# Masking half of the attention weights after the exponential: GpSimd products in place of mask matmuls

## The chip, the cores and the metric

The kernel runs on one core of a Trainium2 chip. The metric is the device time of one execution in microseconds; of the kernel before there are three runs, and a trace of one more execution, taken by the hardware profiler. The engines are called PE (TensorE, matmuls; PEld is its weight load), DVE (VectorE), ACT (ScalarE), POOL (GpSimd) and SP (SyncE, which issues the DMAs).

## The reference

Input: x of 16 batches x 512 nodes x 256 features, one adjacency matrix of 512 x 512 (about 2% of its entries are not zero), and weights. What is computed, for each batch:

```
h  = layernorm(x + (D^-1/2 adj D^-1/2) (x W_gcn) + b_gcn)
q, k, v = h W_qkv                      # 8 heads of 32
s  = q k^T / sqrt(32);  s = -inf where adj == 0
a  = softmax(s) v;  o = a W_proj + b_proj
out = layernorm(h + o + layernorm(o) * gamma + beta)
```

Everything is in f32 from outside. Inside, most matmuls run on values that are split in a high and a low part (hi, lo), with three products for one.

## The kernel before

All 16 batches pass through a software pipeline. One round of it (the function step, once on each engine) has 16 slots, here called steps 0 to 15, and works on several batches at once: the attention of batch i, the first layer and the projections for q, k, v of the batches that follow, the output projection and the last normalisations of those before. Batches 0 to 3 are unrolled, batches 4 to 13 run in a hardware loop of five iterations with two batches each, and the rest is unrolled again. The order on each engine is written out by hand: in a step each engine goes through its list, and semaphores with counted values tie the engines together.

Attention does its scores twice. The first time (score, L426) a tile of 128 queries x 512 keys is computed; DVE adds a mask of -1e30 and takes the row's maximum (mask_and_max, L746), and ACT takes the exponential with a row sum (exp_row, L572). From maximum and sum comes c, a number for each query, which is carried into two spare rows of q_stack by DMA (load_c), so that the second scores come out normalised.

The second time (score_t, L446 and L449) the tile is transposed: 128 keys x 512 queries, one for each head and each of four key tiles m = 0 to 3. Here the mask is a matmul of its own: the identity times negmask_t[:, m] (-1e30 where adj is zero) goes into the PSUM bank with start=True, and the product of k_stack and q_stack is added to it. ACT takes the exponential from the bank into pt (exp_t, L564). Then weigh (L462) multiplies pt by v for four heads.

A unit u is one key tile for two heads. Sixteen units make a batch: u = 0 to 7 for the first group of four heads, 8 to 15 for the second, and the key tile of a unit is m = u // 2 % 4. Units 0 to 3 are done in steps 12 to 15, units 4 to 15 in steps 0 to 11 of the next round; so units 8 to 11 fall in steps 4 to 7. The weighing of a key tile stands in the odd step that is two after its last unit.

Rings tie PE and ACT closely: three PSUM banks for the second scores (a score waits for the exponential three before it), two banks for the first scores (a score waits for the row maximum two tiles earlier), four pt buffers of two tiles each (an exponential waits for the weighing of the unit four before it), and four buffers for neg_s.

Other names that matter below: split_x makes x_hi and x_lo (L687, L689, in steps 1, 3, 5, 6); yt_lo_part (L693, in step 4) makes the low part of the transposed layer output, and project (L399) runs on PE after it; queries_keys (L294) leaves its sum for qk_hi (L530 on ACT) and qk_lo (L708 on DVE); newton (L768 to L773, in steps 2, 7, 15) finishes an inverse root from small tiles of 128x4. GpSimd has, after some preparation (L899), only add_beta (L909), two sums of 128x512 a batch in steps 10 and 12, each of which waits for the residual L824 of two batches earlier.

## Time and profile before

| what | value |
|---|---|
| median of 3 runs | 1001.67 us (1000.72 to 1004.8) |
| the profiled execution's own time | 1000.82 us |
| its span | 999.0 us |
| PE busy | 907.8 us, 91% |
| ACT busy | 781.6 us, 78% |
| DVE busy | 735.3 us, 74% |
| POOL busy | 57.0 us, 6% |
| mean granted clock of TensorE | 0.978 |
| mask matmul L446 | 512 of 128x512, bf16 |

The busy time of an engine counts each instant once, but a matmul is listed with its whole duration, which overlaps that of the next: 390 ns for one mask matmul, while matmuls in a row start about 0.23 us apart. The trace lacks some matmul records (436 of the 512 mask matmuls are there). The chain of work is followed back from the last instruction, at each step to what released it; an engine's share of the chain says how much of the span it decided. "Issue" is time in which an engine waited for nothing that the profile shows.

### The profile page before, as it was taken

The numbers are of one execution on the slowest core, as the hardware profiler recorded it, in microseconds if no ns is written. First come the engines' busy times: TensorE is split into PE (matmuls) and PEld (weight loads), VectorE is DVE, ScalarE is ACT, GpSimd is POOL, SyncE is SP. The second block draws the span as 40 slices with busy tenths as digits, with TensorE's granted clock in tenths as the row PEclk, the third lists the DMA queues.
The fourth block names the chain that finished last, engine by engine and source line by source line (L and its number), as shares of the span: only waits on it lengthen the run. The fifth ranks groups of instructions, "written<-read, shape, count | busy, mean of one in ns | idle before, by whom it ended". The sixth has DMA issues, their size and how long they took to land.

```text
span 999.0 us, 17937 instructions
## 1 busy us (share of the span) xinstructions
PE 907.8 (91%) x4852; PEld 575.1 (58%) x4928; DVE 735.3 (74%) x2332; ACT 781.6 (78%) x1933; POOL 57.0 (6%) x53
## 2 busy tenths in 40 slices
PE   2677899999999999899999999999998999999883
PEld 2565656556565656556665665657565665655441
DVE  7437675787878787687877788787877778787856
ACT  2115898888889888888879888788979888899971
POOL 6001000010000101010000101000010101000100
PEclk9976999999999999999999999999999999999997
DMA  4084916255564526346552626455452634555001
GB/s 123 22 105 64 125 37 88 39 79 82 75 96 66 75 64 88 65 64 95 74 97 44 88 51 87 74 75 95 65 75 56 88 70 64 86 65 86 2 22 42
DMA packets 48797, 71.40 MB, mean 71 GB/s; under 512 B 4992, under 2 KB 23360, under 8 KB 48704
## 3 DMA queue, kind: packets, MB, share of 16 engines
q1 hardware_dynamic: 48704, 70.47, 46.5%
q14 instruction: 73, 0.60, 0.3%
q8 instruction: 20, 0.33, 0.2%
HBM read 11.21 MB, written 8.39 MB: 20 GB/s over the span
## 4 chain that ended last, share of the span: by engine, by line
PE 65%; ACT 10%; DVE 8%; issue 6%; DMA 1%; ACTq 0%; DVEq 0%; SPq 0%
PE ps L294 19%; PE ps L449 10%; PE ps L462 10%; PE ps L426 8%; PE ps L325 8%; PE ps L446 7%; ACT neg_s L572 5%; ACT pt L564 3%; DVE neg_s L746 2%; PE ps L399 1%; DVE y L789 1%; DVE yt_lo L693 1%; PE ps L338 1%; DVE stats L753 1%; ACT yt_hi L520 1%
## 5 line engine op out<-in xcount | busy, mean ns | idle before, releaser
L746 DVE CUSTOM_DVE_ANT_0 neg_s<-ps,negmask 128x512 f32<-128x512 f32 x512 | 332.3, 686 | 124.2 <-issue 80.4
L572 ACT ACTIVATE neg_s<-neg_s,neg_max 128x512 f32<-128x512 f32 x512 | 369.4, 724 | 47.6 <-DVE neg_max L746 31.4
L564 ACT ACTIVATE pt<-ps 128x512 f32<-128x512 f32 x512 | 275.8, 596 | 10.1 <-PE ps L449 10.1
L449 PE MATMUL ps<-q_stack,k_stack 98*128 98x512 f32 x512 | 270.9, 583 | 2.6 <-DMA q_stack<-c_rows 2.6
L446 PE MATMUL ps<-negmask_t,ident_b 128*128 128x512 bf16 x436 | 169.9, 390 | 15.2 <-ACT pt L564 15.1
L426 PE MATMUL ps<-k_stack,q_stack 96*128 96x512 f32 x512 | 169.6, 408 | 6.2 <-DVE neg_max L746 5.8
L462 PE MATMUL ps<-pt,v 128*32 128x512 f32 x1024 | 136.2, 604 | 0.0
L446 PEld LDWEIGHTS ps<-negmask_t,ident_b 128*128 128x128 bf16 x512 | 49.4, 96 | 132.1 <-issue 85.2
L426 PEld LDWEIGHTS ps<-k_stack,q_stack 96*128 96x128 f32 x512 | 98.1, 192 | 35.5 <-DVE neg_max L746 15.4
L449 PEld LDWEIGHTS ps<-q_stack,k_stack 98*128 98x128 f32 x512 | 102.5, 200 | 3.5 <-DMA q_stack<-c_rows 3.0
L572 ACT ACTIVATION_READ_ACCUMULATOR neg_s<-neg_s,neg_max 128x1 f32 x512 | 101.8, 199 | 0.0
L909 POOL TENSOR_TENSOR yb<-y,beta 128x512 f32<-128x512 f32 x32 | 41.3, 1294 | 884.6 <-DVE res L824 821.2
L708 DVE SCALAR_TENSOR_TENSOR stage_lo<-ps,stage_hi 128x512 fp32r<-128x512 f32 x64 | 44.3, 692 | 47.8 <-ACT stage_hi L530 47.3
L530 ACT ACTIVATE stage_hi<-ps 128x512 fp32r<-128x512 f32 x64 | 38.3, 598 | 42.6 <-PE ps L294 35.4
L325 PE MATMUL ps<-at_hi,x_hi 128*128 128x512 f32 x128 | 54.7, 428 | 11.0 <-DVE x_lo L689 11.0
L294 PE MATMUL ps<-yt_hi,wq_hi 128*128 128x512 f32 x128 | 55.1, 430 | 1.6 <-DVE yt_lo L693 1.4
L325 PE MATMUL ps<-at_lo,x_hi 128*128 128x512 f32 x128 | 51.7, 404 | 0.0
L294 PE MATMUL ps<-yt_hi,wq_lo 128*128 128x512 f32 x128 | 51.6, 403 | 0.0
L294 PE MATMUL ps<-yt_lo,wq_hi 128*128 128x512 f32 x128 | 51.6, 403 | 0.0
L325 PE MATMUL ps<-at_hi,x_lo 128*128 128x512 f32 x128 | 51.4, 401 | 0.0
L325 PEld LDWEIGHTS ps<-at_hi,x_hi 128*128 128x128 f32 x128 | 25.0, 196 | 38.4 <-issue 29.4
L462 PEld LDWEIGHTS ps<-pt,v 128*32 128x32 f32 x1024 | 20.2, 108 | 44.7 <-issue 42.7
(106 smaller groups left out, 1463.9 us busy)
## 6 DMA issues: line engine op xcount, KB each, us to landing
q_stack<-stage_hi SPq DMA_DIRECT2D x64, 256.0 KB, 6.9
k_stack<-stage_hi SPq DMA_DIRECT2D x64, 256.0 KB, 8.0
x_raw<-in_x SPq DMA_DIRECT2D x32, 256.0 KB, 2.8
q_stack<-stage_lo SPq DMA_DIRECT2D x32, 256.0 KB, 5.6
k_stack<-stage_lo SPq DMA_DIRECT2D x32, 256.0 KB, 9.7
out<-res SPq DMA_DIRECT2D x16, 512.0 KB, 3.2
pt<-in_adj SPq DMA_DIRECT2D x1, 1024.0 KB, 5.6
q_stack<-c_rows SPq DMA_DIRECT2D x64, 8.0 KB, 1.9
```

The costliest lines, as they stand in the source:

```text
L294: last = nc.tensor.matmul(dst, a, b, start=first and n == 0, stop=n == len(terms) - 1)
L325: last = nc.tensor.matmul(ps[:, misc_bank(c), :], p, q, start=half == 0 and n == 0, stop=half == 1 and n == len(terms) - 1)
L426: nc.tensor.matmul(ps[:, SA + turn % 2, :], q_stack[parity(b)][0:KS, g * J + j, t * P:(t + 1) * P], k_stack[parity(b)][0:KS, g * J + j, :] ...
L446: nc.tensor.matmul(ps[:, bank, :], ident_b[:, :], negmask_t[:, m, :], start=True, stop=False)
L449: nc.tensor.matmul(ps[:, bank, :], k_stack[parity(b)][0:KC, h, m * P:(m + 1) * P], q_stack[parity(b)][0:KC, h, :], start=False, stop=True) ...
L462: last = nc.tensor.matmul(ps[j * HD:(j + 1) * HD, AV, :], v[:, parity(b), m, h * HD:(h + 1) * HD], pt[:, u % PT_RING, j % 2, :], start=m = ...
L530: nc.scalar.activation(stage_hi[:, which, :], ps[:, misc_bank(2 * g + which), :], ACT.Copy, scale=(SCALE, 1.0)[which]).then_inc(qk_hi_set, 1)
L564: nc.scalar.activation(pt[:, u % PT_RING, n, :], ps[:, st_bank(u, n)[0], :], ACT.Exp).then_inc(p_exp, 1)
L572: nc.scalar.activation(neg_s[:, k % MS_RING, :], neg_s[:, k % MS_RING, :], ACT.Exp, bias=neg_max[:, parity(b), col], scale=-1.0, accum_out ...
L708: nc.vector.scalar_tensor_tensor(stage_lo[:, which, :], ps[:, misc_bank(2 * g + which), :], (SCALE, 1.0)[which], stage_hi[:, which, :].bit ...
L746: nc.vector.tensor_tensor_reduce(out=neg_s[:, k % MS_RING, :], in0=ps[:, SA + (k if k < 4 else k + 1 if k < 20 else k + 2) % 2, :], in1=ne ...
L909: nc.gpsimd.tensor_tensor(yb[:, parity(b), tiles, :], y[:, parity(b), tiles, :], beta[:, :].unsqueeze(1).to_broadcast([P, 2, D]), ALU.add) ...
```

## The change

For the key tiles m = 0 and 1 the mask matmul goes; the product of k_stack and q_stack opens the bank itself (start=True). The exponential of these tiles is taken unmasked. Then GpSimd multiplies the tile in place by keep_t, which is 1 where adj is not zero and 0 elsewhere. Both operands are read as int32, so the bits of the exponential are kept or set to zero. The weighing of m = 0 and 1 waits for a new semaphore, p_masked, where it waited for p_exp. For m = 2 and 3 nothing changes. The mask negmask_t is halved, keep_t has four bytes an entry for two key tiles.

```diff
+        keep_t = sb("keep_t", [P, T // 2, N], i32)
-        negmask_t = sb("negmask_t", [P, T, N], bf16)
+        negmask_t = sb("negmask_t", [P, T // 2, N], bf16)
...
-                        nc.tensor.matmul(ps[:, bank, :], ident_b[:, :], negmask_t[:, m, :], start=True, stop=False)
+                        if m >= T // 2:
+                            nc.tensor.matmul(ps[:, bank, :], ident_b[:, :], negmask_t[:, m - T // 2, :], start=True, stop=False)
...
-                                         q_stack[parity(b)][0:KC, h, :], start=False, stop=True).then_inc(st_made, 1)
+                                         q_stack[parity(b)][0:KC, h, :], start=m < T // 2, stop=True).then_inc(st_made, 1)
...
-                    pe.wait_ge(p_exp, upto(2 * UNITS, b, 2 * (g * 2 * T + 2 * m + 2)))
+                    if m < T // 2:
+                        pe.wait_ge(p_masked, upto(UNITS, b, 2 * (g * T + 2 * m + 2)))
+                    else:
+                        pe.wait_ge(p_exp, upto(2 * UNITS, b, 2 * (g * 2 * T + 2 * m + 2)))
...
-            nc.vector.tensor_scalar(negmask_t[:, :, :], ps[:, 0:4, :], 0.0, NEG, ALU.is_equal, ALU.mult)
+            nc.vector.tensor_scalar(keep_t[:, :, :], ps[:, 0:T // 2, :], 0.0, None, ALU.not_equal)
+            nc.vector.tensor_scalar(negmask_t[:, :, :], ps[:, T // 2:T, :], 0.0, NEG, ALU.is_equal, ALU.mult)
...
+            def mask(b, u):
+
+                m = u // 2 % T
+                if live(b) and m < T // 2:
+                    for n in range(2):
+                        pool.wait_ge(p_exp, upto(2 * UNITS, b, 2 * u + n + 1))
+                        tile = pt[:, u % PT_RING, n, :].bitcast(i32)
+                        nc.gpsimd.tensor_tensor(tile, tile, keep_t[:, m, :], ALU.mult).then_inc(p_masked, 1)
...
             def step(i):
                 for s in range(SLOTS):
+                    mask(*unit_of_slot(i, s))
                     if s in (10, 12):
                         add_beta(i, s // 2 - 5)
```

The instructions move on two engines. On PE, in the part ahead of the loop, step 7 of a round (unit 11, the weighing of m = 0 of the second group of heads, then the aggregation of a later batch) reads before the change:

```order
L446 MATMUL ps<-negmask_t,ident_b 128x512 [waits p_exp]
L449 MATMUL ps<-q_stack,k_stack 128x512
L446 MATMUL ps<-negmask_t,ident_b 128x512 [waits p_exp]
L449 MATMUL ps<-q_stack,k_stack 128x512
L426 MATMUL ps<-k_stack,q_stack 128x512 [waits row_max] x2
L462 MATMUL ps<-pt,v 32x512 [waits p_exp,v_set,ot_lo_set]
L462 MATMUL ps<-pt,v 32x512 x3
L325 MATMUL ps<-at_hi,x_hi 128x512 [waits x_split,qk_lo_set]
```

And the same step after it:

```order
L451 MATMUL ps<-q_stack,k_stack 128x512 [waits p_exp] x2
L427 MATMUL ps<-k_stack,q_stack 128x512 [waits row_max] x2
L467 MATMUL ps<-pt,v 32x512 [waits p_masked,v_set,ot_lo_set]
L467 MATMUL ps<-pt,v 32x512 x3
L326 MATMUL ps<-at_hi,x_hi 128x512 [waits x_split,qk_lo_set]
```

The two mask matmuls are gone, the waits for the bank stand at the product itself, and the weighing waits for p_masked. On GpSimd, ahead of the loop, what stood after the preparation was only the sums with beta of four batches, two each:

```order
L909 TENSOR_TENSOR yb<-y,beta 128x512 [waits y_set,consts_made]
L909 TENSOR_TENSOR yb<-y,beta 128x512
L909 TENSOR_TENSOR yb<-y,beta 128x512 [waits y_set]
L909 TENSOR_TENSOR yb<-y,beta 128x512
L909 TENSOR_TENSOR yb<-y,beta 128x512 [waits ln2_step,y_set]
L909 TENSOR_TENSOR yb<-y,beta 128x512 [waits ln2_step]
```

Now the products (L915) stand between them, each with a wait for its exponential:

```order
L924 TENSOR_TENSOR yb<-y,beta 128x512 [waits y_set,consts_made]
L915 TENSOR_TENSOR pt<-pt,keep_t 128x512 [waits p_exp] x2
L924 TENSOR_TENSOR yb<-y,beta 128x512
L915 TENSOR_TENSOR pt<-pt,keep_t 128x512 [waits p_exp] x14
L924 TENSOR_TENSOR yb<-y,beta 128x512 [waits y_set]
L915 TENSOR_TENSOR pt<-pt,keep_t 128x512 [waits p_exp] x2
L924 TENSOR_TENSOR yb<-y,beta 128x512
```

The second sum with beta of a batch now comes behind the two products of unit 0; of the other 14, six belong to steps 13 to 15 and eight to steps 4 to 7 of the next round.

## Rows read from the trace of the kernel before

**Rows 1.** The page: each engine's busy us (share of the span) and xinstructions.
```profile
PE 907.8 (91%) x4852; PEld 575.1 (58%) x4928; DVE 735.3 (74%) x2332; ACT 781.6 (78%) x1933; POOL 57.0 (6%) x53
```

**Rows 2.** The page: the chain that ended last, by engine and by line.
```profile
PE 65%; ACT 10%; DVE 8%; issue 6%; DMA 1%; ACTq 0%; DVEq 0%; SPq 0%
PE ps L294 19%; PE ps L449 10%; PE ps L462 10%; PE ps L426 8%; PE ps L325 8%; PE ps L446 7%; ACT neg_s L572 5%; ACT pt L564 3%; DVE neg_s L746 2%; PE ps L399 1%; DVE y L789 1%; DVE yt_lo L693 1%; PE ps L338 1%; DVE stats L753 1%; ACT yt_hi L520 1%
```

**Rows 3.** Stretches: us, busy us of each engine (xinstructions), PEclk, DMA, GB/s.
```profile
441.00:555.50 114.50, 110.45 (x605) 70.03 (x614) 89.22 (x290) 96.53 (x240) 5.14 (x4) 1.00 0.50 75
...
894.00:945.00 51.00, 47.06 (x245) 25.06 (x248) 39.26 (x127) 48.00 (x121) 3.85 (x3) 1.00 0.34 49
```

**Rows 4.** The chain in order of time, 497 to 612: start us, us, what.
```profile
506.55 0.23 PE ps L446
...
511.81 0.59 ACT ot_hi L555
...
517.27 3.89 issue
...
534.79 0.69 DVE yt_lo L693
535.53 0.39 PE ps L399
...
569.78 0.23 PE ps L446
```

**Rows 5.** POOL's timeline: start us, us, instruction, idle before it and its releaser.
```profile
497.52 1.29 POOL L909 TENSOR_TENSOR yb<-y,beta 128x512 f32<-128x512 f32 x1 [48.84 <-DVE res L824]
...
611.88 1.29 POOL L909 TENSOR_TENSOR yb<-y,beta 128x512 f32<-128x512 f32 x1 [48.84 <-DVE res L824]
```

**Rows 6.** POOL by form: xcount, busy us, mean ns of one, idle before.
```profile
L909 POOL TENSOR_TENSOR yb<-y,beta 128x512 f32<-128x512 f32 x32 | 41.3, 1294 | 884.6 <-DVE res L824 821.2 <-DVE y L789 63.4
...
L899 POOL TENSOR_TENSOR wq_lo<-y,wq_hi 128x128 fp32r<-128x128 f32 x8 | 4.9, 645 | 4.6 <-ACT wq_hi L509 4.6
```

**Rows 7.** Timeline of step 6 to 7, ACT and PE.
```profile
541.57 0.60 ACT L530 ACTIVATE stage_hi<-ps 128x512 fp32r<-128x512 f32 x1 [1.09 <-PE ps L294]
...
543.62 1.08 ACT L564 ACTIVATE pt<-ps 128x512 f32<-128x512 f32 x2
...
544.53 0.10 PEld L446 LDWEIGHTS ps<-negmask_t,ident_b 128*128 128x128 bf16 x1 [0.25 <-ACT pt L564]
```

**Rows 8.** Timeline: exponentials of units 8 and 11, and the weighing after unit 11.
```profile
535.36 1.08 ACT L564 ACTIVATE pt<-ps 128x512 f32<-128x512 f32 x2
...
546.49 1.09 ACT L564 ACTIVATE pt<-ps 128x512 f32<-128x512 f32 x2
...
552.31 1.06 PE L462 MATMUL ps<-pt,v 128*32 128x512 f32 x8
```

**Rows 9.** Filling phase, POOL beside DVE; then two lines of DVE, ns min/median/max.
```profile
48.34 2.68 POOL L909 TENSOR_TENSOR yb<-y,beta 128x512 f32<-128x512 f32 x2 [27.05 <-DVE y L789]
...
48.43 1.45 DVE L689 TENSOR_TENSOR x_lo<-x_raw,x_hi 128x256 fp32r<-128x256 f32 x1
...
L689 DVE TENSOR_TENSOR x_lo<-x_raw,x_hi x64: 424/426/1454, 25.2 to 829.8; 128x256 fp32r<-128x256 f32 x64
...
L746 DVE CUSTOM_DVE_ANT_0 neg_s<-ps,negmask x512: 669/686/694, 78.5 to 953.9; 128x512 f32<-128x512 f32 x171
```

**Rows 10.** Timeline of DVE in steps 5 to 8.
```profile
541.70 0.43 DVE L689 TENSOR_TENSOR x_lo<-x_raw,x_hi 128x256 fp32r<-128x256 f32 x1
...
545.93 0.69 DVE L708 SCALAR_TENSOR_TENSOR stage_lo<-ps,stage_hi 128x512 fp32r<-128x512 f32 x1 [0.56 <-ACT stage_hi L530]
...
549.50 0.69 DVE L746 CUSTOM_DVE_ANT_0 neg_s<-ps,negmask 128x512 f32<-128x512 f32 x1 [1.20 <-PE ps L426]
```

More of the change, by code:

```diff
@@ L6, in gcn_attention_resnorm_kernel @@
 def gcn_attention_resnorm_kernel(nc: bass.Bass, x, adj, w_gcn, b_gcn, w_qkv, w_proj, b_proj, ln_gamma, ln_beta, out):
-    f32, f32r, bf16 = mybir.dt.float32, mybir.dt.float32r, mybir.dt.bfloat16
+    f32, f32r, bf16, i32 = mybir.dt.float32, mybir.dt.float32r, mybir.dt.bfloat16, mybir.dt.int32
     ALU, ACT, AX = mybir.AluOpType, mybir.ActivationFunctionType, mybir.AxisListType
@@ L163, in gcn_attention_resnorm_kernel @@
             sem(n) for n in ("row_max", "c_step", "c_rows_set", "ln1_step", "y_set", "ln2_step", "res_set"))
-        yb_set = sem("yb_set")
+        yb_set, p_masked = sem("yb_set"), sem("p_masked")
         block = ctx.enter_context(nc.Block())
```

## The prediction

> **What bounds the kernel now.** I read the engines' shares of the span first [rows 1]: PE is busy 91%, ACT 78%, and GpSimd (POOL) 6%, so the engine that gets the new work is nearly empty, and the one that loses work is the fullest. A busy share alone does not say what a removed instruction is worth, so the chain that ended last came next [rows 2]: PE makes 65% of it, ACT 10%, DVE 8%, and the mask matmul L446 alone 7%, which is 70 us of the 999. Then the stretches [rows 3]: in one loop iteration in the middle (two batches, 114.5 us) PE is busy 110.5 us, DVE 89.2, ACT 96.5. These busy times hold the overlap of neighbours (a matmul of 0.39 us starts 0.23 us after the one before it), so PE is close to its limit but not at it.
>
> Where it is not, the chain in order of time tells [rows 4]. From step 5 of a batch to the end of step 13 it runs on PE alone, with 0.23 us for a mask matmul. In the batch that ends a loop iteration it leaves PE at 511.81 for ACT, stays on ACT through steps 14 and 15, then comes a gap of 3.89 us that no wait explains (the program's loop begins anew there: ACT and DVE stand still), and it returns to PE only at 535.53, behind the DVE remainder of step 4. In the other batch of the iteration the chain stays on PE through steps 14, 15, 0 and 1 as well; the mask matmul at 569.78 is one of its step 14.
>
> **What the change takes away.** Each batch loses 16 of its 32 mask matmuls: two in each of steps 4 to 7 (units 8 to 11) and two in each of steps 12 to 15 (units 0 to 3). That is 256 in all; at 0.23 us each [rows 4] 58.9 us, the most that the change can give by way of PE. Step by step I credit less:
> - Step 4, two matmuls: nothing. PE stands there for the remainder yt_lo before L399 [rows 4], and these matmuls are ahead of that wait.
> - Steps 5 to 7, six matmuls, 1.38 us: not all of it. In step 7 the second score needs a bank that the first exponential of step 6 empties [rows 7]. ACT gets its work of step 6 when PE ends the sums of step 5 (L530 waited 1.09 us for them) and ends that exponential at about 544.2 (two take 1.08 us from 543.62, so one 0.54 to 0.6); the second mask matmul of step 7 starts at 544.53, behind a wait of 0.25 us for it. Only step 5's 0.46 moves ACT forward. PE could be there 1.15 us sooner with the mask matmuls of steps 5, 6 and the first of step 7 gone, but the bank comes only about 0.5 us sooner; the seventh's own 0.23 is then also saved. I take 0.72 us.
> - Steps 12 and 13, four matmuls: 0.92 us whole. PE carries the chain there, as the mask matmul at 506.55 in step 13 shows.
> - Steps 14 and 15, four matmuls: 0.92 us in a batch where PE keeps the chain, nothing in the batch that ends a loop iteration, where ACT has it until the gap.
>
> A pair of batches gains 0.72 + 0.92 and 0.72 + 0.92 + 0.92, together 4.2 us of the 114.4 from 497.52 to 611.88 [rows 5]. Five iterations: 21.0 us. Four batches ahead of the loop, without its gap, gain 4 x 2.56 = 10.2, of which I take 9, since the first overlaps the filling of the pipeline. The last two batches have fewer sums on PE and ACT is busy 48.0 of 51 us there [rows 3]: 1 us for both. Sum: 31 us.
>
> **What it adds.** GpSimd gets 256 products, 16 in a batch, in runs of eight over four steps. No row shows an integer product; the nearest is the f32 sum of the same 128x512 on the same engine, 1.29 us [rows 6]. The far bound is the strided 128x128 difference there, 645 ns, four times over for 512 columns: 2.58 us. I take 1.29, which is the same shape, two SBUF operands and the same engine; a shorter product could give nothing, since it is not on the path at 1.29. Then eight take 10.3 us. The first exponential of units 8 to 11 is in at about 535.95 (0.59 after 535.36), the last pair starts at 546.49, and the weighing that needs units 10 and 11 stands at 552.31 [rows 8]. Unit 11's two products start near 547.1 and end near 549.7, 2.6 us ahead of it; less the 0.7 that PE gains by then, about 1.9 us are left. Units 8 and 9, which come first in their run, have more. Behind the waiting product on GpSimd's queue stand only further products and the two sums with beta; the second of these now comes after unit 0's products, and its reader, the residual L824, comes two batches later. What PE's longer wait (for the product, not the exponential) would hold back is everything behind the weighing on its queue, and ACT by the ring of four pt buffers. I cost it at nothing; if the cover goes, it costs microsecond for microsecond.
>
> The products also meet DVE. In the filling phase two sums with beta lie at 48.34 to 51.02, and the DVE difference x_lo, which reads two SBUF tiles, began at 48.43 and took 1.45 us, where its median is 0.426 [rows 9]: it was held by 1.03 us, about until the first sum ended. Operations with one operand in PSUM are not stretched: L746, which ran beside many of these sums, lies between 669 and 694 ns in all 512. So the four places are x_lo in steps 5 and 6 and the short chains of two-tile products behind L768 in steps 7 and 15. In step 5 x_lo starts at 541.70 [rows 10], when unit 9's second product, by the same counting, is nearly over, so 0.3 us. In step 6 a hold of up to 1.03 meets 0.56 us in which DVE waits anyway, and in step 7 the next maximum waits 1.20 us for PE [rows 10]; part of this cover goes as PE gets faster. Bounds: nothing (a hold shortens no operation) and 4 x 1.03 = 4.1 us a batch. I take 0.4, nearer the covered end, since behind two of the four DVE stands idle and a third comes late in its product; over 14 batches 6 us.
>
> By the Trainium skill, SBUF — State Buffer, section "SBUF: two separate sides", a VectorE operation with two SBUF inputs and a GpSimd operation that reads SBUF exclude each other for the whole instruction, and the later one fully blocks. The trace agrees, with 1.45 us against 0.426; the first rival below is this rule with no cover at all.
>
> The one pass that made negmask_t becomes two over half the columns each, once, ahead of the loop: I cost the second start at nothing beside the rounding. **Sum:** the profiled execution's own time 1000.82 less 31 plus 6 is 976 us; that time is 0.85 below the median of the runs, 1001.67, which changes nothing here.
>
> **The rivals.**
> 1. *DVE is held and PE waits for its maxima.* One mechanism: every one of the four holds costs its 1.03 us on the path, because a score waits for the maximum two tiles earlier and PE, now faster, has no slack left. 4.1 us x 14 = 58: 1000.8 - 31 + 58 = 1028. It decides from 2.2 us a batch on (31 / 14), so two uncovered holds make it even. For it: the 1.45 us row. Against it: the idle 0.56 and 1.20. Slower: 0.08; half of it, which ends within 0.5%: 0.09.
> 2. *The integer product is slow.* At 2.58 us eight take 20.6 us from 535.95, against 552.31 for the weighing: 4.3 us late in each half, 8.6 a batch, times 14 to 15: about 125 us, so 1125. The point is 16.4 / 8 = 2.0 us a product, 1.9 with PE's gain. For it: nothing but that no row shows an integer product. Against it: 1.29 us for the sum. Chance 0.08.
> 3. *ACT is the next bound at once.* Steps 5 to 7 then give nothing and 12 to 15 alone count: 31 - 10 = 21, less 6 gives 986, with another step or two lost up to 996. For it: 96.5 of 114.5 us busy, and the tie in step 7. Chance of 988 to 996: 0.12.
> 4. *PE gives it all back.* No hold, step 7's wait dissolves as ACT also moves forward, steps 14 and 15 count in every batch: up to 58.9, so 942; between 940 and 962: 0.13.
>
> **How the numbers follow.** My case, 962 to 988, has 0.50; its ends are the bank of step 7 free or not, and the holds between none and half. Faster by over 0.5% (about what a measurement of this kernel can tell from no change) is my case and rivals 3 and 4: 0.75. Within 0.5%, 996.7 to 1006.7: 0.09. Slower: 0.08 + 0.08 = 0.16. From 955 to 1003 lie my case, rival 3, somewhat over half of rival 4 and most of the even case, 0.8 in all. The likeliest alone: 962 to 988.
>
> **What would show it.** Right: the pair of batches falls from 114.4 to about 110.7; the products are 1.3 us each and PE waits for p_masked nowhere for long; PE's idle time grows little while ACT's and DVE's share rises; in step 7 the second score waits for ACT more than 0.25 us. Wrong in the products' price: a mean near 2 us or more, and the weighing of m = 1 waiting for GpSimd. Wrong in the holds: x_lo or the L768 chain at over 1 us in most batches, with PE's score L427 waiting for the maximum behind them. Wrong in PE's credit: the gap between 0.23 times 256 and the gain lying in other steps than 4, 7, 14 and 15.

## The result: the change is slower, not faster

| | before | after |
|---|---|---|
| median | 1001.19 us (999.68 to 1004.8, 6 runs) | 1008.99 us (1007.74 to 1011.62, 6 runs) |
| ratio | | 1.0073, 95% interval 1.0051 to 1.0095 |
| profiled execution, own time | 1000.82 us | 1007.74 us |
| its span | 999.0 us | 1005.9 us |
| mean granted clock of TensorE | 0.978 | 0.953 |

The forecast was 976 us, with 955 to 1003 as the range. The kernel became 7.8 us (0.7%) slower, and lies outside the range.

These lines of the page of the changed kernel answer to [rows 1, 2]: busy time of each engine, the chain by engine, and the groups of the product and of the weighing that waits for it (busy us, mean ns, idle before it and its releaser).

```profile
PE 882.9 (88%) x4672; PEld 563.4 (56%) x4672; DVE 817.9 (81%) x2333; ACT 786.9 (78%) x1933; POOL 381.3 (38%) x309
...
PE 50%; DVE 18%; issue 10%; ACT 9%; POOL 1%; DVEq 1%; DMA 1%; ACTq 0%; POOLq 0%; SPq 0%
...
L915 POOL TENSOR_TENSOR pt<-pt,keep_t 128x512 int32<-128x512 int32 x256 | 325.7, 1295 | 472.6 <-ACT pt L569 472.6
...
L467 PE MATMUL ps<-pt,v 128*32 128x512 f32 x1024 | 141.8, 627 | 1.9 <-POOL pt L915 1.9
```

PE has 25 us less busy time, so work did leave it. DVE, which gets no new work but one small pass ahead of the loop, is busy 82.6 us longer, and its share of the chain goes from 8% to 18%, while PE's falls from 65% to 50%. The product costs 1.295 us, and PE's matmuls waited for it once, for 1.9 us. So neither the price of a product nor the wait for it explains the loss; DVE and the "issue" share (6% before, 10% now) are the two places to look.

The two stretches of [rows 3], in the changed kernel (the same columns):

```profile
441.00:555.50 114.50, 105.39 (x573) 67.52 (x575) 97.94 (x284) 96.20 (x238) 45.80 (x36) 0.99 0.50 75
...
894.00:945.00 51.00, 44.43 (x213) 24.25 (x213) 40.05 (x115) 43.56 (x111) 22.53 (x18) 0.90 0.27 42
```

In the middle DVE went from 89.2 to 97.9 us and ACT stayed as it was. Near the end the clock fell from 1.00 to 0.90, and every engine but POOL does less in the same 51 us, so that stretch got longer.

The first sums with beta of three batches, as in [rows 5]:

```profile
491.12 1.29 POOL L924 TENSOR_TENSOR yb<-y,beta 128x512 f32<-128x512 f32 x1 [6.73 <-DVE res L830]
...
552.04 1.28 POOL L924 TENSOR_TENSOR yb<-y,beta 128x512 f32<-128x512 f32 x1 [6.73 <-DVE res L830]
...
607.67 1.29 POOL L924 TENSOR_TENSOR yb<-y,beta 128x512 f32<-128x512 f32 x1 [6.72 <-DVE res L830]
```

The pair takes 116.55 us; it took 114.4, and the forecast was about 110.7. The two batches differ: 60.9 us for the one in which the loop begins anew, 55.6 for the other. Before they took 58.0 and 56.3, by the sum at 555.56 that stands between the two of [rows 5]. So the change gains 0.7 us in a batch without a loop start and loses 2.9 in this one with it, the dearest of four; the others took 58.6 to 60.1.

**Where DVE's time went.** The durations of five DVE lines of the changed kernel, ns min/median/max, first and last start, and count:

```profile
L693 DVE CAST x_hi<-x_raw x64: 268/289/1441, 24.8 to 826.1; 128x256 fp32r<-128x256 f32 x64
...
L695 DVE TENSOR_TENSOR x_lo<-x_raw,x_hi x64: 424/426/1460, 25.1 to 826.4; 128x256 fp32r<-128x256 f32 x64
...
L769 DVE TENSOR_SCALAR var_eps<-mean_var x48: 170/946/1157, 44.5 to 999.9; 128x4 f32<-128x4 f32 x48
...
L774 DVE TENSOR_TENSOR rstd<-root x48: 152/994/1203, 45.2 to 1000.5; 128x4 f32<-128x4 f32 x48
...
L776 DVE SCALAR_TENSOR_TENSOR rstd<-rstd,var_eps x48: 161/164/1211, 45.4 to 1000.7; 128x4 f32<-128x4 f32 x48
```

And three of the same lines in the kernel before:

```profile
L687 DVE CAST x_hi<-x_raw x64: 271/289/368, 24.9 to 829.5; 128x256 fp32r<-128x256 f32 x64
...
L763 DVE TENSOR_SCALAR var_eps<-mean_var x48: 169/170/172, 45.5 to 993.0; 128x4 f32<-128x4 f32 x48
...
L768 DVE TENSOR_TENSOR rstd<-root x48: 144/157/164, 46.2 to 993.6; 128x4 f32<-128x4 f32 x48
```

Two of the operations on 128x4 elements, 0.16 to 0.17 us long, now take about 1 us at the median. Three entries of DVE's timeline show three of them in one batch of the changed kernel (start us, us):

```profile
592.20 1.15 DVE L769 TENSOR_SCALAR var_eps<-mean_var 128x4 f32<-128x4 f32 x1
...
596.34 1.44 DVE L693 CAST x_hi<-x_raw 128x256 fp32r<-128x256 f32 x1
...
599.97 0.99 DVE L774 TENSOR_TENSOR rstd<-root 128x4 f32<-128x4 f32 x1
```

The products of GpSimd that ran beside them, two in each entry:

```profile
590.77 2.55 POOL L915 TENSOR_TENSOR pt<-pt,keep_t 128x512 int32<-128x512 int32 x2 [0.85 <-ACT pt L569]
595.10 2.52 POOL L915 TENSOR_TENSOR pt<-pt,keep_t 128x512 int32<-128x512 int32 x2 [1.78 <-ACT pt L569]
598.41 2.54 POOL L915 TENSOR_TENSOR pt<-pt,keep_t 128x512 int32<-128x512 int32 x2 [0.78 <-ACT pt L569]
```

The pairs end at 593.32, 597.62 and 600.95 us, the three DVE operations at 593.35, 597.78 and 600.96: each of these holds lasted until the product ended, however small the held operation was. Two of the three read only one SBUF tile (0.170 and 0.289 us without a product beside them). The prediction's own row for a hold [rows 9] was of an operation with two. Not every operation from SBUF is held: the statistics (BATCH_NORM_STATS2 from o) began at 590.93 beside the first pair and took 416 ns in the mean in both kernels. By the Trainium skill, SBUF — State Buffer, section "SBUF: two separate sides", the exclusive lock is taken by a DVE operation with two SBUF inputs and also by one in a 2-port performance mode. The trace agrees with the first half, with 994 ns at the median for L774; L769 (946 ns) and L693, with one SBUF input, are held too, but no row here shows the mode in which they ran.

**Which holds reach the path.** The chain in order of time, in the same batch of the changed kernel:

```profile
570.60 1.00 DVE rstd L774
571.63 1.22 DVE rstd L776
...
575.72 0.50 PE ps L427
...
592.36 0.90 issue
593.27 0.29 DVE x_hi L693
...
596.47 0.50 PE ps L427
```

In step 15 the two held operations of the chain behind the inverse root lie on the path, and PE's score L427 follows. Between the weighings of steps 5 and 7 it is var_eps, which the prediction does not list: 0.90 us of its 1.15 stand in the chain as "issue", from 592.36 until x_hi starts. So part of the larger "issue" share is a held DVE operation. The two held operations at 596.34 and 599.97, x_hi in step 6 and the chain of step 7, are not in the chain.

**What waits for DVE.** PE's loading of the keys for a score, behind the maximum two tiles earlier: us in all, times, longest. Before:

```profile
PEld ps L426 <- DVE neg_max L746: 15.4, 27, 2.6
```

After:

```profile
PEld ps L427 <- DVE neg_max L752: 39.2, 83, 2.8
```

**The loop start.** ACT's first work and PE's first matmul after it, in the timeline of the changed kernel:

```profile
515.49 0.72 ACT L577 ACTIVATE neg_s<-neg_s,neg_max 128x512 f32<-128x512 f32 x1 [5.72 <-issue]
...
518.03 0.39 PE L448 MATMUL ps<-negmask_t,ident_b 128*128 128x512 bf16 x1 [4.27 <-ACT pt L569]
```

Three stretches of 2 us from there (columns of [rows 3]: PE, PEld, DVE, ACT and POOL busy, then PEclk):

```profile
517.00:519.00 2.00, 0.97 (x4) 0.59 (x4) 1.83 (x11) 2.00 (x6) 0.00 (x0) 0.98 0.14 49
519.00:521.00 2.00, 2.00 (x10) 0.24 (x9) 1.86 (x8) 1.97 (x8) 0.00 (x0) 0.50 0.01 4
521.00:523.00 2.00, 2.00 (x16) 2.00 (x13) 0.38 (x1) 1.51 (x4) 0.00 (x0) 0.66 0.00 0
```

The same place in the timeline of the kernel before:

```profile
521.25 0.72 ACT L572 ACTIVATE neg_s<-neg_s,neg_max 128x512 f32<-128x512 f32 x1 [3.98 <-issue]
...
523.79 0.39 PE L446 MATMUL ps<-negmask_t,ident_b 128*128 128x512 bf16 x1 [1.62 <-ACT pt L564]
```

Its stretches there:

```profile
519.00:521.00 2.00, 2.00 (x13) 1.66 (x13) 1.01 (x4) 0.00 (x0) 0.00 (x0) 1.00 0.01 4
521.00:523.00 2.00, 1.17 (x8) 0.71 (x7) 1.06 (x3) 1.75 (x4) 0.00 (x0) 1.00 0.86 285
523.00:525.00 2.00, 1.21 (x8) 0.74 (x12) 1.79 (x12) 2.00 (x8) 0.00 (x0) 1.00 0.37 117
```

ACT stands 5.72 us instead of 3.98 (at the other three loop starts 4.79 to 4.94, against 3.94 to 4.12 in the kernel before). PE had work left for most of that before; now it stands 4.27 us in one piece, and when it comes back the granted clock is at 0.50, the lower of its two levels (1.2 of 2.4 GHz), and then at 0.66. Those two stretches alone lose (0.50 + 0.34) x 2 = 1.7 us of full-speed work. The clock falls to 0.50 at two of the other three loop starts as well; at the last it stays at 1.00, though PE stood 3.49 us there, and that batch is the cheapest of the four, 58.6 us. The time from the weighing of step 1 to that of step 3, just behind the gap, is 7.6 to 7.7 us at the three and 6.2 at the last (6.1 without a loop start): by this the clock costs about 1.5 us at a loop start, and the longer gap the rest.

### The profile page after: what moved, and what is told of

Its sections match the earlier page's. It is cut to its first block, busy times and chain, and to the rows that moved or that the text cites. A ratio compares the mean times of both kernels' runs of the same rounds, so it can differ in the third digit from the quotient of the medians.

```text
span 1005.9 us, 17979 instructions
## 1 busy us (share of the span) xinstructions
PE 882.9 (88%) x4672; PEld 563.4 (56%) x4672; DVE 817.9 (81%) x2333; ACT 786.9 (78%) x1933; POOL 381.3 (38%) x309
## 4 chain that ended last, share of the span: by engine, by line
PE 50%; DVE 18%; issue 10%; ACT 9%; POOL 1%; DVEq 1%; DMA 1%; ACTq 0%; POOLq 0%; SPq 0%
PE ps L295 13%; PE ps L467 9%; PE ps L326 8%; PE ps L427 7%; DVE neg_s L752 7%; PE ps L451 6%; ACT neg_s L577 4%; PE ps L448 4%; ACT pt L569 2%; DVE stats L759 2%; DVE rstd L776 1%; PE ps L400 1%; DVE y L795 1%; ACT ot_hi L560 1%; DVE rstd L774 1%
## 5 line engine op out<-in xcount | busy, mean ns | idle before, releaser
L915 POOL TENSOR_TENSOR pt<-pt,keep_t 128x512 int32<-128x512 int32 x256 | 325.7, 1295 | 472.6 <-ACT pt L569 472.6
L451 PE MATMUL ps<-q_stack,k_stack 98*128 98x512 f32 x512 | 229.1, 507 | 16.1 <-ACT pt L569 12.1
L427 PE MATMUL ps<-k_stack,q_stack 96*128 96x512 f32 x512 | 183.5, 423 | 14.9 <-DVE neg_max L752 8.5
L467 PE MATMUL ps<-pt,v 128*32 128x512 f32 x1024 | 141.8, 627 | 1.9 <-POOL pt L915 1.9
L427 PEld LDWEIGHTS ps<-k_stack,q_stack 96*128 96x128 f32 x512 | 98.5, 193 | 66.6 <-DVE neg_max L752 39.2
L451 PEld LDWEIGHTS ps<-q_stack,k_stack 98*128 98x128 f32 x512 | 96.9, 198 | 36.7 <-ACT pt L569 25.6
L448 PE MATMUL ps<-negmask_t,ident_b 128*128 128x512 bf16 x256 | 102.2, 399 | 15.7 <-ACT pt L569 15.5
L448 PEld LDWEIGHTS ps<-negmask_t,ident_b 128*128 128x128 bf16 x256 | 25.1, 98 | 78.5 <-issue 43.0
```

The lines of the kernel that those rows point to most:

```text
L427: nc.tensor.matmul(ps[:, SA + turn % 2, :], q_stack[parity(b)][0:KS, g * J + j, t * P:(t + 1) * P], k_stack[parity(b)][0:KS, g * J + j, :] ...
L448: nc.tensor.matmul(ps[:, bank, :], ident_b[:, :], negmask_t[:, m - T // 2, :], start=True, stop=False)
L451: nc.tensor.matmul(ps[:, bank, :], k_stack[parity(b)][0:KC, h, m * P:(m + 1) * P], q_stack[parity(b)][0:KC, h, :], start=m < T // 2, stop= ...
L467: last = nc.tensor.matmul(ps[j * HD:(j + 1) * HD, AV, :], v[:, parity(b), m, h * HD:(h + 1) * HD], pt[:, u % PT_RING, j % 2, :], start=m = ...
L915: nc.gpsimd.tensor_tensor(tile, tile, keep_t[:, m, :], ALU.mult).then_inc(p_masked, 1)
```

## The experiments

The theory after the comparison: the mask matmuls are worth about what was forecast; holds of DVE take that back; the loop start does the rest. The rivals: PE's credit was never there; the wait for the product costs it; the loss is of the loop alone. The kernel before had medians of 1002.87, 1000.44, 1000.51 and 999.71 us in the four groups of runs (e1 to e4, e5 to e8, e9 to e12, e13 and e14). "Period" is the distance of the first sums with beta of successive batches.

**e1, e2, e3: credit, holds and waiting, each alone.**

e1, no products; those tiles stay unmasked:

```diff
-                    if m < T // 2:
-                        pe.wait_ge(p_masked, ...)
-                    else:
-                        pe.wait_ge(p_exp, ...)
+                    pe.wait_ge(p_exp, ...)
...
-                    mask(*unit_of_slot(i, s))
```

> The change without its GpSimd products: the mask matmuls of key tiles 0 and 1 are gone, the weighing waits for the exponential as before, and these tiles stay unmasked in the second scores. Theory A (PE's credit was sound, the products take it back): 965 to 978 us, close to 1000.8 - 31 = 970. Theory B (PE's credit itself was wrong, another engine bounds at once): 990 or more. Either way DVE busy falls back from 818 us to about 735.

Measured 979.95 us, ratio 0.9756 [0.9702, 0.9811]. Periods 53.5 to 53.6 without a loop start, 58.7 to 59.6 with one. The credit is 2.8 us in a batch without a loop start (forecast 2.56), but a batch with one takes 0.7 to 1.4 us more than before, where 1.64 were to be gained. In all 23 us, not 31, and just above the 965 to 978 that were expected.

e2, the kernel before, with 256 products on a spare tile that nobody reads:

```diff
+        idle = sb("idle", [P, 2, N], i32)
...
+                        nc.gpsimd.tensor_tensor(idle[:, n, :], idle[:, n, :], keep_t[:, 0, :], ALU.mult).then_inc(p_masked, 1)
```

> The kernel before, with all its mask matmuls, and beside it 256 GpSimd products of 128x512 on a spare tile, issued as in the change (each waits for its exponential), with nobody waiting for them. Theory A (VectorE operations are held by the products and PE waits for VectorE): slower than before by 10 to 35 us, with DVE busy up by 50 to 85 us. Theory C (the holds are hidden, and what costs is that PE waits for the product): the same as before within 4 us.

Measured 1020.01 us, ratio 1.0158 [1.0101, 1.0215]. All matmuls stay, nobody waits for a product, and the kernel is 17 us slower. GpSimd's presence alone costs that.

e3, the changed kernel with its products on a spare tile, and the weighing waiting for the exponentials only (the masked tiles stay unmasked):

```diff
-                        nc.gpsimd.tensor_tensor(tile, tile, keep_t[:, m, :], ALU.mult).then_inc(p_masked, 1)
+                        nc.gpsimd.tensor_tensor(idle[:, n, :], idle[:, n, :], keep_t[:, m, :], ALU.mult).then_inc(p_masked, 1)
```

> The change with its products on a spare tile and the weighing waiting for the exponential: PE's credit and the holds together, but no wait for a product. Theory A: 995 to 1003 us, that is 25 to 30 above the run without products. Theory C: within 5 us of the run without products. The change itself lies above this run by what the wait for a product costs, by its chain 8 to 10 us at the end of the last batch.

Measured 1012.09 us, ratio 1.0092 [1.0065, 1.0119], no faster than the changed kernel, and above the 995 to 1003 that were expected. Waiting for the product therefore costs nothing that can be measured; e3 less e1, 32 us, is what the products do merely by running. Near its end the chain of e3 in order of time (start us, us, what) goes through held operations:

```profile
976.91 1.23 DVE rstd L774
978.16 1.22 DVE rstd L777
979.40 2.88 DVE res L814 x2
```

The same two L814 operations take 0.79 us a little later in that chain.

**e4, move the held operations into steps without products** (a miss):

```diff
-                    if s == 7:
+                    if s == 8:
                         ln2_rstd(back)
...
-                    if s == 15:
-                        ln3_finish(back)
+                    if s == 0:
+                        ln3_finish(minus(i, 3))
...
+                    for t in range(T):
+                        if s == (1, 3, 5, 5)[t]:
+                            split_x(minus(i, -2), t)
```

> The change with VectorE's two-port work moved out of the products' way: the inverse root of the second normalisation from step 7 to step 8, the finish of the last one from step 15 to step 0 of the next round (its store goes with it), and the fourth split of x from step 6 to step 5. Theory A: faster than the change by 10 to 20 us, so 990 to 999, with L774 and L776 back near 0.16 us in the median and DVE busy down by some 50 us. Theory C: as the change, 1007 to 1010.

Measured 1026.16 us, ratio 1.0233 [1.0169, 1.0296]. The holds did go: DVE is busy 767 us instead of 818, and L776's operation is back at 206 ns or less in the mean. But periods rose to 55.7 to 57.4 and 62.6 to 63.9. By the starts of the weighings in the two traces, a batch without a loop start regains 0.64 us from step 15 to step 1. It loses 0.44 from 1 to 3, where the four passes of the last finish and their chain, now listed in step 0, run; 0.66 from 5 to 7, where the fourth split now follows the held var_eps; and in some batches 1.55 from 7 to 9, where the second root's chain now stands. At a loop start ACT stands 5.9 to 6.0 us. A hold is dear or cheap by where it stands, and so is the operation itself.

**e5, the last two batches keep all their mask matmuls, no products there:**

```diff
+    def by_product(b, m):
+        return m < T // 2 and not (isinstance(b, int) and b >= B - 2)
```

> The change for batches 0 to 13 only; the last two batches keep all their mask matmuls and have no products. Theory A (VectorE is held by products; in the last batches, with little other work left for TensorE, nothing hides that): 8 to 11 us faster than the change, so 998 to 1001. Rival (the end is longer for its lower granted clock, whatever the products do): within 3 us of the change, 1006 to 1010.

Measured 1002.95 us, ratio 1.0033 [1.0013, 1.0052], 6 us less than the changed kernel (4 by the ratios) and 2 above the expected 998 to 1001. From batch 13's sum to the end the kernel before takes 158.5 us (840.53 to 999.0), the changed one 168.5 (837.45 to 1005.9), e5 159.8 (841.03 to 1000.8). The last batches, forecast to gain 1 us, lose 10.

**e6, e7: both kernels written out without the loop:**

```diff
-            for i in range(-2, 4):
-                step(i)
-            with eng.Fori(0, (B - 6) // 2) as r:
-                step((r, 4))
-                step((r, 5))
-            for i in range(B - 2, B + 2):
+            for i in range(-2, B + 2):
                 step(i)
```

> The kernel before with its loop written out (all rounds unrolled). Theory L (each start of the loop's body costs time, in the kernel before 1.8 us a start): 990 to 995. Rival (the gap is the loading of the program, and written out it is paid elsewhere): 999 to 1005.

> The change with its loop written out. Theory L: in the change a batch with the loop's start takes 60.0 us against 55.5 without, so four starts and the entry give 18 to 22 us: 986 to 992, and the change would then be even with the kernel before written out or faster. Rival (as above): 1004 to 1010.

Measured: e6 994.38 us, ratio 0.9926 [0.9902, 0.9951], periods 56.3; e7 988.44 us, 0.9894 [0.9852, 0.9935], periods 55.3. Without the loop the change is some 6 us faster by the medians and 3 by the ratios, whose intervals overlap, so that it is faster at all is not clear of the noise. The loop costs the kernel before 7 us and the changed one 20. By the periods of the looped kernels the four loop starts cost 1.6 to 1.9 us each before, 7 in all, and 3.0 to 5.3 each, 17 in all, after.

**e8, the short chains behind two of the inverse roots done by GpSimd** (five 128x4 operations each, in steps 6 and 14, DVE waits for them):

```diff
-                    newton(1, ln2_step, LN2_STEPS, b, 9, ln2_root, upto(4, b, 2))
+                    dve.wait_ge(ln2_step, upto(LN2_STEPS, b, 12))
...
+                    if s == 6:
+                        newton_on_pool(1, minus(i, 2), 9, upto(4, minus(i, 2), 2))
```

> The change with the two short chains for the inverse roots of the second and the last normalisation taken from VectorE and done on GpSimd, ahead of the products of steps 6 and 14, as five small GpSimd operations each; VectorE only waits for their result. Theory A (the holds at L774 to L779 are the dearest, 46 of the 83 us by which VectorE's busy time grew): faster than the change by 8 to 16 us, 993 to 1001, and a batch without the loop's start at 54.3 to 54.9 us. Rival (what moves the chain is where VectorE's other work stands in the batch, as the run with the moved work, 17 us slower, could mean): within 4 us of the change or slower.

Measured 1007.35 us, ratio 1.0068 [1.0047, 1.009]. Periods of 54.3 to 54.7 without a loop start, as forecast, but 59.6 to 61.9 with one: the total missed its 993 to 1001. What is saved in the batches comes back at the loop start, as with the change itself.

**e9 to e12: the same questions without the loop.**

e9 is e1 written out.

> Both kernels without the loop, and no products at all (the tiles of the first two key tiles stay unmasked; the weighing waits for the exponentials). This measures what the 256 removed mask matmuls are worth where no loop starts anew. Theory A (the credit is 2.8 us in every batch, as between loop starts in the looped kernel without products; the loop hid it): periods between first sums with beta near 53.5 against 56.3, the whole 14 x 2.8 = 39 us below the kernel before written out (994), so 952 to 960. Rival B (PE cannot use it because ACT or the granted clock takes over as soon as the pauses at the loop starts are gone): periods at 54.5 or above, 968 or more. The prediction's own count for such a kernel is 14 x 2.56 + 1 = 37 us.

e10 is e2 written out.

> The kernel before, written out without the loop, plus the 256 products on a spare tile that nobody waits for. Theory A (holds of DVE by GpSimd cost about 0.65 us in a batch in the steady state and the rest, some 11 us, in the last two batches): periods near 56.95 against 56.32, total 994 + 9 + 11, so 1009 to 1018. Rival B (the holds cost only where a loop starts anew): periods of 56.3, total below 1000.

Sums with beta of two successive batches of e9, the kernel with neither mask matmuls of the first two key tiles nor products (53.55 us):

```profile
422.56 1.30 POOL L916 TENSOR_TENSOR yb<-y,beta 128x512 f32<-128x512 f32 x1 [46.15 <-DVE res L822]
...
476.11 1.30 POOL L916 TENSOR_TENSOR yb<-y,beta 128x512 f32<-128x512 f32 x1 [46.14 <-DVE res L822]
```

The same of e7, with the products (55.29 us):

```profile
428.50 1.30 POOL L919 TENSOR_TENSOR yb<-y,beta 128x512 f32<-128x512 f32 x1 [6.49 <-DVE res L825]
...
483.79 1.29 POOL L919 TENSOR_TENSOR yb<-y,beta 128x512 f32<-128x512 f32 x1 [6.50 <-DVE res L825]
```

PE's loading for a score behind DVE's maxima (us, times, longest), in e9:

```profile
PEld ps L422 <- DVE neg_max L744: 22.7, 47, 2.7
```

And in e7:

```profile
PEld ps L422 <- DVE neg_max L747: 44.1, 92, 2.8
```

All four kernels without the loop, by the same two views:

| written out | mask matmuls | products | period | PE's loads wait for maxima | median |
|---|---|---|---|---|---|
| e6 | 512 | none | 56.3 us | 18.2 us | 994.38 us |
| e10 | 512 | 256, nobody waits | 56.5 us | 20.1 us | 1006.95 us |
| e9 | 256 | none | 53.6 us | 22.7 us | 957.71 us |
| e7 | 256 | 256 | 55.3 us | 44.1 us | 988.44 us |

e9, ratio 0.9564 [0.954, 0.9588], is 36.7 us below e6, where the prediction's count for a kernel with no loop start is 37: PE's credit was right, to the size, away from the loop. It was right in its parts too: by the starts of the weighings in a batch, e9 gains on e6 0.92 us in steps 12 and 13, 0.93 in 14 and 15, 0.45 in 4 and 5 and 0.45 in 6 and 7, where the prediction had 0.92, 0.92, 0.46 and 0.26.

e10, ratio 1.0057 [1.0039, 1.0074], fell between its two expectations. Its DVE is busy 802.8 us against e6's 734.2, and of these 69 us only 0.2 us in a batch reach the path while all mask matmuls stay; 9.9 of its 12.9 us more of span lie behind batch 13's sum, where PE has fewer sums. In e7, where PE is 2.8 us faster in a batch, the holds make DVE 83 us busier and cost 1.7 (55.3 less 53.6), and 8.9 us behind batch 13's sum (166.6 against 157.7, at granted clocks of 0.91 and 0.92, so the clock does not make this end longer): e7 less e9 is 31 us. Of the 1.7, 0.63 us lie from the weighing of step 15 to that of step 1, 0.87 from step 5 to step 7, behind var_eps, and 0.25 from 9 to 11. In e10 the first two are nothing (0.02 at most).

Part of that is lost cover: var_eps of step 5 is held for 0.50 us in e10 (0.67 less 0.17) at no cost, and for 0.99 in e7 (1.16 less 0.17) at 0.87, so in e7 only 0.12 us of it is covered, where e10 covers at least 0.50. The other part is that the products fall otherwise: the chain of step 15 is held for 1.04 us in e10 and for 1.97 in e7, of which 1.34 are covered even there. This is the rule of the case: neither the holds nor their cover can be read from the kernel before, since the matmuls that the change removes were part of the cover.

e11 is e7 with the last two batches as in e5.

> The changed kernel written out without the loop, and the last two batches with all their mask matmuls and no products. Theory A (what the products cost in the last two batches is the same with and without the loop): 988 less 6, so 979 to 985, periods of 55.3 until batch 13 as before. Rival B (the 6 us of the looped kernel came from a higher granted clock after the last loop start): 987 or more.

Measured 983.46 us, ratio 0.9803 [0.976, 0.9846]: 5 us less than e7 by the medians and 9 by the ratios, where the loop gave 6 and 4.

e12 is e11 with the chains of e8 on GpSimd.

> The changed kernel written out, the last two batches with mask matmuls and no products, and the short chains of 128x4 operations behind the inverse roots of both later layer norms done by GpSimd in steps 6 and 14. Theory A (a batch between loop starts gains 0.7 to 1.0 us when these chains leave DVE, as in the looped kernel, where the loop starts gave it back): periods of 54.3 to 54.7, total 966 to 975. Rival B (the holds only move to the other DVE operations): periods of 55.0 to 55.3, total 979 to 985, as without the move.

Measured 970.61 us (968.94 to 970.73), ratio 0.9686 [0.9661, 0.9712], periods 54.66. It is 30 us below the kernel before in the same group of runs, 24 below that kernel written out (e6), and beats both kernels of the case. The 0.63 us from step 15 to step 1 are gone; the 0.87 from 5 to 7, behind var_eps, stay. The holds that remain are of var_eps, x_lo and x_hi, and a new one, the largest, of the four last passes L842, which now run beside products: in the changed kernel they took 22.1 us, 409 ns each (DVE lines of e12: busy us, mean ns):

```profile
L842 DVE TENSOR_SCALAR res<-res,mean_var,rstd 128x256 f32<-128x256 f32 x64 | 45.4, 771 | 2.9 <-POOL rstd L921 2.9
L694 DVE TENSOR_TENSOR x_lo<-x_raw,x_hi 128x256 fp32r<-128x256 f32 x64 | 41.8, 653 | 2.2
L768 DVE TENSOR_SCALAR var_eps<-mean_var 128x4 f32<-128x4 f32 x48 | 29.8, 620 | 1.6
L692 DVE CAST x_hi<-x_raw 128x256 fp32r<-128x256 f32 x64 | 27.5, 430 | 5.7 <-DMA x_raw<-in_x 5.7
```

**e13, e14: is it the missing mask matmuls ahead of the loop start that make it dear?** In every odd batch, in whose steps 12 to 15 an iteration ends, units 0 to 3 keep their mask matmuls; e13 with products elsewhere, e14 with none at all:

```diff
+    def by_product(b, u):
+        return u // 2 % T < T // 2 and not (parity(b) and u < 2 * T)
```

> The changed kernel in its loop, but in every odd batch (the one in whose steps 12 to 15 an iteration ends) units 0 to 3 keep their mask matmuls and get no products. Theory A (the missing mask matmuls ahead of the loop start are what makes it dear): the period with a loop start falls from 60.0 to 58.5 or less, TensorE stands less than 3 us there and its granted clock stays at 1.00; with the period between loop starts unchanged near 55.4, five times 1.5 to 2.5 us, so 996 to 1002. Rival B (the loop start is dear for another reason; these batches only lose 0.9 us of credit and some holds): period 59.5 to 61, total 1005 to 1012.

> As the kernel without products (980), tiles of the first two key tiles unmasked, but in every odd batch units 0 to 3 keep their mask matmuls. Theory A: the period with a loop start falls from 59.2 to 58 or less, ScalarE stands about 4 us instead of 4.9, the clock stays at 1.00, total 971 to 977. Rival B: period 59.5 to 60.5, ScalarE stands 4.9 us still, total 980 to 986.

The loop start in the timeline of e14:

```profile
513.28 0.72 ACT L582 ACTIVATE neg_s<-neg_s,neg_max 128x512 f32<-128x512 f32 x1 [3.92 <-issue]
...
515.82 0.39 PE L456 MATMUL ps<-negmask_t,ident_b 128*128 128x512 bf16 x1 [1.54 <-ACT pt L574]
```

Its stretches there:

```profile
515.00:517.00 2.00, 1.18 (x8) 0.74 (x12) 1.83 (x11) 2.00 (x8) 0.00 (x0) 1.00 0.44 133
517.00:519.00 2.00, 2.00 (x17) 1.17 (x10) 1.86 (x8) 1.97 (x7) 0.00 (x0) 1.00 0.01 4
```

With eight matmuls back, ACT stands 3.92 us (4.92 in e1 at the same loop start), PE 1.54 (3.48 in e1), and the clock stays at 1.00. The period with a loop start is 57.1 to 57.3 in three of four, against 55.3 for the odd batch without one: 1.8 to 2.0 us for a loop start, as in the kernel before, where e1 pays 5.1 to 6.0. In e13 two of the four cost 1.7 and 1.8. So in five of the eight loop starts the price is back at that of the kernel before: it is those matmuls that cover it. Three stay dear. At the first one of either run ACT stands 4.9 us; at the last one of e13 ACT stands 3.96 and PE 1.59, as at the cheap ones, but the clock falls to 0.59 all the same. The totals do not follow: e14 983.8 us, ratio 0.9813 [0.9758, 0.9867], e13 1012.07 us, 1.0114 [1.0075, 1.0153], both missing theory A's total. In e14 each kept set costs PE 1.8 us in every odd batch, the three without a loop start included (55.3 against 53.6), and the first loop start stayed dear; e13's first 215 us took 7.6 us more than the changed kernel's, its clock in the profile being 0.90 between 100 and 150 us. Covering a loop start with work that is not needed buys nothing; taking the loop away does.

## Why the prediction was wrong, step by step

By medians the result is the sum of three terms: -36.7 (credit without the loop, e9 less e6) + 30.7 (products, e7 less e9) + 13.7 (what the loop costs more: 20.5 less 6.8) = +7.7. The terms are successive differences, so they add up to the result by construction; what they show is how it splits. By the ratios, and by the periods of the two profiles, the third is nearer 10; the second is by the ratios 33.

The forecast missed by 33 us. The holds make 25 of them (31 for 6), credit and loop together 8 (23 us gained, as in e1, for 31). The step that failed is therefore first the sizing of the holds at 0.4 us a batch, and then the credit for the batch that ends an iteration. Neither alone makes the kernel slower: with the credit of 31 these holds would end even, and with holds of 6 this loop would leave it 17 us faster.

1. **Price of a product, 1.29 us:** 1.295. The second rival (slow integer product) falls.
2. **Waiting for the product, costed at nothing:** right. PE waited 1.9 us once, and e3 without the wait is no faster.
3. **PE's credit:** 2.56 us in a batch without a loop start was 2.8, by the right steps (e9). What failed is "0.72 + 0.92" for the batch that ends an iteration: measured 0.7 to 1.4 the other way (e1). The prediction saw that ACT holds the chain through the gap [rows 4], and credited nothing in steps 14 and 15; it left out that PE's own work was what filled the gap, that ACT's gap could grow (3.98 to 4.8 and more), and that PE would come back at the lower clock level. The gap has no term in its sum, beside the 0.92 us that it withheld in each such batch; the loop cost 10 to 14 us more than in the kernel before.
4. **Holds, 0.4 us a batch or 6 us:** measured 1.7 in a batch and 9 behind batch 13's sum, 31 in all, between its bounds of 0 and 4.1 a batch. This is the largest miss. Two things were wrong. The list of four places was not all: var_eps (24.5 us more busy time in all), x_hi (4.1) and, in e12, L842, with one SBUF input, are held too, and var_eps alone stands, by the chain, for 0.87 of the 1.7. Of the listed places, x_lo (9.7 us more) and the chain of step 7 cost nothing that the weighings show; the chain of step 15 cost 0.63 (the chains together are 46 us busier). And the cover was read from idle time of DVE in the kernel before [rows 10], which is right for that kernel (0.2 us a batch in e10), but not for one whose PE has just become faster, where less is covered and the holds last longer. The prediction says "part of this cover goes as PE gets faster" and gives it no size.
5. **Last two batches, a gain of 1 us:** a loss of 10 in the profiles, of which e5 gives 8.7 back (6 by the medians). The credit did come (e9 is 1.6 us shorter there than e6); the loss is the 9 us of holds counted above. ACT is as busy as PE in the stretch of [rows 3] (48.0 and 47.1 us); that the holds lie open for this reason is not shown.
6. **The rivals:** the first, DVE held and PE waiting for its maxima, is what happened, at half its price and in part at other places than its four. It had 0.08, and 0.09 for a half of it; a rule and a row that agreed spoke for it, and two idle gaps of DVE against it. ACT as the next bound did not come: its busy time in the middle stretch is 96.2 against 96.5.

What stays open: why ACT itself stands a microsecond longer at the loop start when PE has less queued, and what decides whether the clock falls there (it stayed at 1.00 behind a stand of PE of 3.49 us and fell behind one of 1.59). That the longer stand follows PE's mask matmuls is shown by three of four loop starts of e14 and three of e13; by what way is not. By the Trainium skill, Runtime: NRT & Kernel Launch, section "Instruction fetch mechanics", a taken branch to a target outside the two pages of instructions at hand stalls until the page is fetched by DMA. The traces agree in that ACT stands 3.8 to 5.8 us at each of the four loop starts of e1, e2, e3, e5 and both kernels of the case, and at most 1.3 us at a time in the middle of e7. The 0.25 us from the weighing of step 9 to that of step 11 was not followed to its cause.

## What to carry to other kernels

Work that is moved to GpSimd is priced by what it holds up on VectorE, not by its own wait: list every VectorE operation in those steps that reads only SBUF, however small, at up to one GpSimd operation each, until a trace shows which of them are held (here two-input operations, casts and scalar operations were, statistics were not). Then see which of them the next score waits for. Take the cover for it from the kernel as it will be: idle time beside the engine that you are about to make faster may not be cover any more, and what holds may fall at another time. And where a program loop begins anew, look at which engine's leftover work bridges the gap before taking that work away.

## What was not expected of the hardware

- A 128x4 operation of DVE (0.157 us) took 0.99 us at the median and up to 1.20 beside 1.295 us GpSimd products; single-input ones too (0.170 to 0.946, x_hi up to 1.441, and in e12 the scalar pass of 128x256 from 0.408 at the median up to 1.389).
- An int32 product of 128x512 takes GpSimd 1.295 us, the f32 sum of that shape 1.290.
- A small GpSimd operation of 128x4 takes 0.20 us, against 0.16 on DVE: the five operations of the chains of e12 ran at 200 to 202 ns in the mean.
- A loop start cost 1.6 to 1.9 us a time in one kernel and 3.0 to 5.3 in another with the same ACT program, by what PE had left to do; about 1.5 of it is the granted clock of 0.50 behind three of the four.
